# A gated product moved ahead of a mask step, and half of the last block's even magnitudes in PSUM

### Which function is being tuned?

```python
def _sparsify_2to4(h):                    # h: (8, 512, 2048)
    g = h.reshape(B, S, I // 4, 4)
    a = jnp.abs(g)
    _, idx = jax.lax.top_k(a, 2)          # the two largest of each four stay
    mask = (pos == idx[..., 0:1]) | (pos == idx[..., 1:2])
    return (g * mask.astype(g.dtype)).reshape(B, S, I)

def ffn(x):                               # w_gate, w_up: 512 x 2048, w_down: 2048 x 512
    h = silu(x @ w_gate) * (x @ w_up)
    return _sparsify_2to4(h) @ w_down

x = x + 0.5 * ffn(layernorm(x))
x = x + attention(layernorm(x))           # 16 heads of 32, rotary, softmax
x = x + 0.5 * ffn(layernorm(x))           # the same weights again
```

### Which lines change?

In the first block of each layer the second block's first gated product is issued ahead of the tenth mask step instead of behind it. For the second half of the last block ScalarE's Abs of two tiles is cut in two: the even tile's magnitudes go to PSUM, into the two gate banks whose Silu is done, and the odd tile's to SBUF as before. VectorE's comparisons, maximum and minimum of that half read (and the minimum writes) the even magnitudes there.

```diff
--- before.py
+++ after.py
@@ -136,6 +136,8 @@
 
         gu = banks[:, 0:4, :].rearrange("p (s k) n -> p s k n", s=2)
         y = banks[:, 4:8, :]
+
+        even_magnitudes = banks[:, 0:4:2, :]
         V_BANK, VALUE_BANK, SUM_BANK = 7, 6, 7
 
         KEYS = -1
@@ -633,6 +635,11 @@
             def magnitudes(f, u, pair, part):
                 at = part_columns(u, part)
                 act.wait_ge(h_done, step_count(f, u, 2 * pair + 1))
+                if u == LAST and part == 1:
+                    act.wait_ge(silu_done, step_count(f, u, pair + 2))
+                    act.activation(even_magnitudes[:, pair, at], h[u % 2][:, 2 * pair, at], ACT.Abs)
+                    act.activation(mag[:, 2 * pair + 1, at], h[u % 2][:, 2 * pair + 1, at], ACT.Abs).then_inc(mag_done, 1)
+                    return
                 act.activation(mag[:, 2 * pair:2 * pair + 2, at], h[u % 2][:, 2 * pair:2 * pair + 2, at],
                                ACT.Abs).then_inc(mag_done, 1)
 
@@ -753,7 +760,7 @@
 
 
                 at = part_columns(u, part)
-                even, odd = mag[:, 0:R:2, at], mag[:, 1:R:2, at]
+                even, odd = (even_magnitudes if u == LAST and part == 1 else mag[:, 0:R:2, :])[:, :, at], mag[:, 1:R:2, at]
                 before = MASK_STEPS * part_index(f, u, part)
                 dve.wait_ge(mag_done, 2 * (f * (BLOCKS + 1) + u) + (3 + part if parts(u) == 2 else 2))
                 dve.tensor_tensor(first[:, :, at], even, odd, ALU.is_ge).then_inc(mask_step, 1)
@@ -761,8 +768,8 @@
                 dve.wait_ge(mask_step, before + 2)
                 dve.tensor_tensor(even, even, odd, ALU.min).then_inc(mask_step, 1)
                 dve.wait_ge(mask_step, before + 3)
-                dve.tensor_tensor(both[:, 0, at], mag[:, 0, at], top[:, 1, at], ALU.is_ge).then_inc(mask_step, 1)
-                dve.tensor_tensor(both[:, 1, at], mag[:, 2, at], top[:, 0, at], ALU.is_gt).then_inc(mask_step, 1)
+                dve.tensor_tensor(both[:, 0, at], even[:, 0, :], top[:, 1, at], ALU.is_ge).then_inc(mask_step, 1)
+                dve.tensor_tensor(both[:, 1, at], even[:, 1, :], top[:, 0, at], ALU.is_gt).then_inc(mask_step, 1)
 
             def choose(f, u, part):
 
@@ -776,6 +783,9 @@
                 dve.tensor_tensor(keep[:, 0:R:2, at], first[:, :, at], split[:, :, at], ALU.mult).then_inc(mask_step, 1)
                 dve.wait_ge(mask_step, before + 8)
                 dve.tensor_tensor(keep[:, 1:R:2, at], split[:, :, at], keep[:, 0:R:2, at], ALU.subtract).then_inc(mask_step, 1)
+                if u == 0:
+
+                    gated(f, 1, 0)
                 dve.wait_ge(mask_step, before + 9)
                 pairs = keep[:, :, at].rearrange("p (a e) n -> p a e n", e=2)
                 dve.tensor_tensor(pairs, pairs, both[:, :, at].unsqueeze(2).broadcast_to((P, 2, 2, width)),
@@ -809,9 +819,6 @@
                             masked_low(f, u - 1, 0)
                     compare(f, u, 0)
                     choose(f, u, 0)
-                    if u == 0:
-
-                        gated(f, 1, 0)
                     apply(f, u, 0)
                 compare(f, LAST, 1)
                 masked_low(f, LAST, 0)
```

### Where does the old version spend its time?

The page is one execution under the profiler, slowest core; times in us unless marked ns, Lnnn a source line. Parts: engine busy times, 40 slices in busy tenths (PEclk is TensorE's granted clock), DMA queues, the critical chain, the costliest instruction groups (busy, mean ns, idle before and its releaser), DMA issues.

```text
span 392.2 us, 5522 instructions; the slowest of 8 cores (391.3 to 392.2 us)
## 1 busy us (share of the span) xinstructions
PE 379.5 (97%) x2144; PEld 292.5 (75%) x2144; DVE 232.1 (59%) x343; ACT 168.5 (43%) x227; POOL 200.3 (51%) x150
## 2 busy tenths in 40 slices
PE   7899999999999999999999999899999999999996
PEld 5788788888888868776554444698878888888874
DVE  4711864943822996787875966622492863743493
ACT  1744183164055226227486683326445137124120
POOL 3558059177047254395999741318509647213032
PEclk9999999999999999999999999999999999999999
DMA  8956106236124100000040310003703605000002
GB/s 213 279 158 197 72 12 210 102 108 177 40 64 152 52 0 2 0 0 3 2 137 26 104 61 0 0 2 112 208 3 122 201 10 174 31 1 2 0 0 107
DMA packets 9385, 30.82 MB, mean 79 GB/s; under 512 B 1040, under 2 KB 1424, under 8 KB 9360
## 3 DMA queue, kind: packets, MB, share of 16 engines
q1 hardware_dynamic: 9360, 30.48, 24.5%
HBM read 29.43 MB, written 1.05 MB: 78 GB/s over the span
## 4 chain that ended last, share of the span: by engine, by line
PE 75%; DVE 14%; ACT 5%; DMA 2%; issue 2%; POOL 1%; SPq 1%; DVEq 0%; POOLq 0%
PE banks L952 38%; PE banks L960 14%; PE banks L1020 9%; PE banks L1106 5%; PE banks L1070 4%; DMA stage<-weights 2%; PE banks L1027 2%; DVE first L759 2%; DVE top L760 1%; PE banks L1053 1%; DVE mag L762 1%; DVE keep L781 1%; DVE h L788 1%; DVE h L801 1%; PE banks L928 1%
## 5 line engine op out<-in xcount | busy, mean ns | idle before, releaser
L544 POOL TENSOR_TENSOR w<-stage,w 128x1024 fp32r<-128x1024 f32 x26 | 65.1, 2524 | 42.5 <-ACT w L613 42.4
L952 PE MATMUL banks<-xt_hi,w 128*128 128x512 f32 (+1 forms) x304 | 83.5, 358 | 1.7 <-DVE xt_lo L743 0.9
L952 PE MATMUL banks<-xt_hi,wb 128*128 128x512 f32 x256 | 80.0, 390 | 0.9 <-DVE h L801 0.9
L801 DVE TENSOR_TENSOR h<-h,banks 128x512 f32<-128x512 f32 x32 | 22.0, 686 | 96.8 <-ACT h L646 96.8
L646 ACT ACTIVATE h<-banks 128x512 f32<-128x512 f32 x32 | 19.1, 597 | 118.2 <-PE banks L952 118.2
L952 PEld LDWEIGHTS banks<-xt_hi,w 128*128 128x128 f32 x304 | 54.4, 189 | 11.2 <-DVE xt_lo L743 1.6
L952 PEld LDWEIGHTS banks<-xt_hi,wb 128*128 128x128 f32 x256 | 48.0, 188 | 11.7 <-DVE h L801 1.7
L952 PE MATMUL banks<-xt_lo,w 128*128 128x512 f32 (+1 forms) x152 | 54.0, 356 | 0.0
L544 POOL TENSOR_TENSOR odd<-stage,odd 128x1024 fp32r<-128x1024 f32 x8 | 21.4, 2693 | 59.0 <-ACT odd L613 59.0
L952 PE MATMUL banks<-xt_lo,wb 128*128 128x512 f32 x128 | 49.8, 389 | 0.0
L960 PE MATMUL banks<-odd 128*128 128x512 f32 x192 | 45.3, 392 | 1.3 <-POOL odd L571 1.3
(11 more groups left out here) (121 smaller groups left out, 541.3 us busy)
## 6 DMA issues: line engine op xcount, KB each, us to landing
stage<-weights SPq DMA_DIRECT2D x53, 512.0 KB, 4.2
residual<-tokens SPq DMA_DIRECT2D x4, 256.0 KB, 4.4
out<-residual SPq DMA_DIRECT2D x3, 256.0 KB, 2.1
cos<-cosines SPq DMA_DIRECT2D x1, 256.0 KB, 10.0
sin<-sines SPq DMA_DIRECT2D x1, 256.0 KB, 10.6
out<-residual SPq DMA_DIRECT2D x2, 128.0 KB, 1.8
ident<-identity SPq DMA_DIRECT2D x1, 64.0 KB, 5.5
```

Of the source, the lines that this page charges most:

```text
L544: pool.tensor_tensor(piece_home(n, 1), stage[:, n % SLOTS, :], piece_home(n, 0).bitcast(FP32), ALU.subtract).then_inc(w_lo_by_pool, 1)
L801: dve.tensor_tensor(h[u % 2][:, r, :], h[u % 2][:, r, :], gu[:, r % 2, 1, :], ALU.mult).then_inc(h_done, 1)
L952: last = nc.tensor.matmul(gu[:, r % 2, kind, at], w[a][:, k, r, :], xt[b][:, k, at], start=k == 0 and n == 0, stop=k == KC - 1 and n == 2)
```

### What were the times without the change?

| | |
|---|---|
| time, median of 3 runs | 395.69 us (395.52 to 396.54) |
| the profiled execution's own time | 394.26 us |
| its span on the slowest core | 392.2 us |
| TensorE busy | 379.5 us, 97% |
| VectorE, ScalarE, GpSimd busy | 59%, 43%, 51% |
| TensorE's granted clock | full in all 40 slices |
| last mask step of the first block, 128x2048 (line 781) | 1.23 us |

### What happened to the run time?

The kernel now needs 1.3% more time.

The changed kernel takes 400.41 us (399.4 to 401.73) where the kernel before takes 395.61 us: ratio 1.0133, 95% interval 1.0113 to 1.0152. It is 4.8 us slower; 392.8 us had been forecast.

What follows compares the result with a forecast made beforehand. TensorE, busy for 97% of the span, was taken as the bound, so time could come only from its waits: 395.7 - 0.9 (first gain) - 2.0 (second gain) = 392.8 us, range 392.0 to 394.2 us.

Steps and rivals of the forecast that it cites:

- this very clash in the last block: Last block's second mask half: VectorE with both operands in SBUF contends with GpSimd, first comparison 1.22 us against 0.69 us.
- The first gain: Second block's third gate/up tile: TensorE's wait for the first gated product goes, 0.45 us per layer, 0.9 us in all.
- The second gain: Last block's second mask half, even magnitudes in PSUM: TensorE regains 1.0 us per layer around the down products, 2.0 us.
- The 1.5 us of VectorE's time that was to be saved: Last block's second mask half: even magnitudes in PSUM close the table's gaps, 0.53 + 0.54 + 0.42 = 1.5 us of VectorE.
- The way to a slower kernel that the prediction named: Last block: minimum's PSUM write outcosts the contention; second half some 1 us later per layer, about 396.8 us; slower 0.03.

### Why was the prediction wrong?

**The main cause.** The kernel became 4.8 us slower (400.4 us against 395.6 us) because TensorE's earlier start in the second block brought GpSimd's weight subtractions for the third block 0.83 us forward, from 78.37 to 77.54 us, into VectorE's masking of the second block (four instructions, each multiplying a tile by its mask). Two of the four maskings then each waited out a GpSimd subtraction, the four took 6.87 us in place of 2.50, and TensorE idled 2.69 us in each layer for the gated product behind them. On the chip of the experiments the kernel before took 396.2 us. With GpSimd's subtractions held back until the masking was done and all else of the change kept, the kernel took 392.0 us; with TensorE held back instead, by a wait ahead of the second block's third tile, 394.9 us. The moved product without the PSUM magnitudes took 403.6 us, the PSUM magnitudes without the move 393.7 us.

**The step that failed: the sum took TensorE's gain as a plain shift of all that follows.** It subtracted 2 x 0.45 us for the wait that goes, kept the start of VectorE's masking, and had no term for what ScalarE and GpSimd, which follow TensorE, would then meet. The engines did not all shift. The masking of the second block starts behind a mask whose maximum waited out GpSimd's earlier subtractions (3.42 us for that maximum in both kernels). Those began at 59.1 us in both, in a run of subtractions that follows the masked tiles of the first block, and their masking the change left in its place. So VectorE's masking of the second block stayed at 76.5 us, while the chain TensorE, ScalarE, GpSimd came 0.83 us earlier. In the kernel before the two met at the edge: the fourth masking started at 79.05 - 0.69 = 78.36 us and GpSimd at 78.37 us, in the second layer at 318.84 and 318.86 us. On core 1 of that same execution the order was already turned in the second layer: GpSimd started at 318.25 us and the fourth masking at 318.29 us, it took 2.91 us and the four together 4.72 us. TensorE's waits for gated products were as short there as on the other cores, 0.9 us in all, so one held masking still fitted into the slack; with two held and TensorE earlier it no longer did. The prediction had read this very clash in the last block and did not look for it where its own shift would land.

**The first gain was mis-sized, too low.** 0.45 us per layer had been taken from TensorE's wait for the first gated product. The Silu of the second block's third tile came 0.83 us earlier, at 54.16 in place of 54.99 us; 0.05 us of this lies between the two profiles before the change acts (the Silu of the tile before it is at 48.72 and 48.77 us). The other 0.78 us is the wait and a slower pace behind it: the 48 products after the wait took 11.22 us where 10.88 us is their pace.

**The second gain was right.** From the even magnitudes in PSUM 1.0 us per layer was forecast and 1.1 us came (23.1 to 22.0 us for the last down products); alone it made the kernel 2.1 us faster. The 1.5 us of VectorE's time that was to be saved is mis-added: the differences in its table are 0.45, 0.54 and 0.41 us, together 1.4 us, and the 0.53 us came from the longer instructions of the timeline. The time did not rest on it. The reading of it held too: with one operand in PSUM the comparison took 0.68 us beside a GpSimd subtraction, with both in SBUF 1.22 us. The Trainium skill, SBUF — State Buffer, "Who interferes with whom", has the rule: a VectorE instruction with two SBUF inputs contends with a GpSimd instruction that reads SBUF, and one with at most one SBUF input, outside the modes that use both ports, does not. The Trainium skill, SBUF — State Buffer, "Summary: rules for kernel authors", adds that of two such instructions the second to issue is blocked until the first finishes. The trace agrees: the two late maskings, both inputs in SBUF, were held for 2.2 us each, while in the kernel before the gated product at 78.96 us, which reads PSUM, took its 0.68 us beside GpSimd's subtractions of 78.37 to 83.67 us.

**The way to a slower kernel that the prediction named did not happen.** It was a slow write of the minimum to PSUM; the write took 0.70 us, the same as to SBUF. The slower kernel came by another way, which had been given no place in the range of 392.0 to 394.2 us, and a chance of 0.03 for slower was far too sure.

**The clock made the loss larger.** No term stood for it. After the 2.69 us wait the granted clock fell from 2.4 to 1.2 GHz on core 5 in both layers, and 48 products took 12.79 and 12.77 us in place of 10.88 us, 3.8 us together. Of this 0.3 us per layer is not the clock's: on core 0, where the clock fell in one layer only, the 48 products took 11.18 us without a fall. The kernel that holds GpSimd back has no such wait and shows the full clock there. Falls are not bound to this wait: with the PSUM magnitudes alone, core 7 had a granted clock of 0.61 and 0.53 from 152 to 156 us, behind a wait of 0.9 us, and in 18 of the 20 runs of the kernel before that stand beside the experiments at least one core has a mean clock of 0.996 or less. Why one core falls and another does not stays open.

### What carries over to other kernels?

When a change lets the bottleneck engine run ahead, list the engines that follow it and those that stay anchored to something else, and compare the new start times of each pair that can hold each other up; a lead of 0.8 us was enough here to make four maskings 4.4 us longer and to stop TensorE for 2.7 us. VectorE instructions with both operands in SBUF were the exposed ones here: put one operand in PSUM, or tie GpSimd's bulk work to a semaphore that says VectorE's urgent stretch is done. When the profile shows two such starts within some hundredths of a microsecond of each other, any gain ahead of them has to be priced with the clash.

### What was not expected of the hardware?

A VectorE instruction with both operands in SBUF that met a running GpSimd one was held until that one had ended. The third masking ran from 77.69 us for 2.88 us and the fourth from 80.50 us for 2.85 us; the two GpSimd subtractions ran from 77.54 us for 2.49 us and from 79.99 us for 2.82 us. Each masking thus ended 0.54 us after the subtraction that it met, about the 0.60 us that lie from one undisturbed masking to the next. GpSimd pays too: its second subtraction took 2.82 us, where one beside no such masking took 2.40 us. The two engines took turns, so the series of short VectorE instructions paid once per GpSimd instruction, and not only once.

The same 2.69 us of idle time on TensorE was followed by the lower clock on some cores and not on others: in the first layer on core 5 but not on core 0. Of the 1.9 us between their spans 1.6 us is this, 12.79 against 11.18 us for the 48 products. Of the 16 such waits of the profiled execution, two on each core, 11 were followed by a fall.
